# Constants in five packed arrays, zeros stored behind the loads, and a score band in four transfers

## The edit

Packed arrays replace most of the constants' own: first (identity and the two mixing vectors), w_ffn (three weight matrices), few (biases, head mask, scale rows), late (head ones, position bias, masks, gain, output bias), beside w_qkvg and w_out; rows that are the same on all partitions are repeated on the host. Tokens, weights and output are laid out as the chip holds them, 128 rows with all of a partition's data in one piece. The stores of zeros are issued behind all loads. The band is loaded by four transfers of 32 partitions, and waits count them. Where w_out was counted with the late constants, it has a semaphore of its own. The table of places is written out as sums, for the same order. The diff, cut:

```diff
+def spans(*sizes):
+
+    ends = [sum(sizes[:i + 1]) for i in range(len(sizes))]
+    return [(e - n, e) for e, n in zip(ends, sizes)]
+
+
+FEW_AT = spans(DC, DC, DC, H4, D, NO * HC)
+FEW = FEW_AT[-1][1]
+LATE_AT = spans(DC * SUB, NO * H, MASKED * NO, DC, D)
+LATE = LATE_AT[-1][1]
...
         X = sb("X", [P, NT, D])
-        ident = sb("ident_sb", [P, P])
+        first = sb("first_sb", [P, P + 2 * DC])
+        ident, mur, muk = first[:, 0:P], first[:, P:P + DC], first[:, P + DC:P + 2 * DC]
         still = sb("still", [P, P])
 
 
-        wr, wk, wv = (sb(n, [P, DC, D]) for n in ("wr", "wk", "wv"))
-        mur, muk = sb("mur", [P, DC]), sb("muk", [P, DC])
+        w3 = sb("w3", [P, 3, DC, D])
+        wk, wr, wv = (w3[:, i, :, :] for i in range(3))
...
-        att_loads = [
-            (w4[:, :, :], c["w_qkvg"].rearrange("(c p) n -> p c n", p=P)), (bq[:, :], c["q_bias"]),
-            (bk[:, :], c["k_bias"]), (bv[:, :], c["v_bias"].partition_broadcast(P)), (bg[:, :], c["gate_bias"]),
-            (mask4[:, :], c["head_mask"]), (se[:, :], c["scale_rows"])]
-        late_loads = [
-            (ones[:, :, :], c["head_ones"]),
-            (bias[:, 0, :, :].rearrange("p o h -> p (o h)"), c["pos_rows"].partition_broadcast(P)),
-            (mask[:, :, :], c["masks"]), (gn[:, :], c["gain"]),
-            (wo[:, :, :], c["w_out"].rearrange("(c p) n -> p c n", p=P)), (ob[:, :], c["out_bias"].partition_broadcast(P))]
...
-        def band(dram):
-            return bass.AP(dram.tensor, dram.offset, [[SUB * ROW, NSUB], [ROW + H, SUB], [1, NEAR * H]])
+        def band(dram, b):
+            return bass.AP(dram.tensor, dram.offset + SUB * ROW * b, [[ROW + H, SUB], [1, NEAR * H]])
...
-            xv = x_in.rearrange("(t p) d -> p t d", p=P)
-            ov = out.rearrange("(t p) d -> p t d", p=P)
 
             def load_x(g):
                 t, n = X_LOADS[g]
-                sp.dma_start(X[:, t:t + n, :], xv[:, t:t + n, :]).then_inc(x_loaded[g], 16)
+                sp.dma_start(X[:, t:t + n, :], x_in[:, t:t + n, :]).then_inc(x_loaded[g], 16)
 
             load_x(0)
-            sp.dma_start(ident[:, :], c["ident"]).then_inc(S["ident_loaded"], 16)
+            sp.dma_start(first[:, :], c["first"]).then_inc(S["first_loaded"], 16)
+            sp.dma_start(w3[:, 0:2, :, :], c["w_ffn"][:, 0:2, :, :]).then_inc(S["wkr_loaded"], 16)
             load_x(1)
-            for dst, src in ((muk[:, :], c["mu_k"]), (mur[:, :], c["mu_r"])):
-                sp.dma_start(dst, src).then_inc(S["mu_loaded"], 16)
+            sp.dma_start(w3[:, 2, :, :], c["w_ffn"][:, 2, :, :]).then_inc(S["wv_loaded"], 16)
             load_x(2)
-            for dst, src, loaded in ((wk[:, :, :], c["w_k"].rearrange("(c p) n -> p c n", p=P), "wk_loaded"),
-                                     (wr[:, :, :], c["w_r"].rearrange("(c p) n -> p c n", p=P), "wrv_loaded"),
-                                     (wv[:, :, :], c["w_v"].rearrange("(c p) n -> p c n", p=P), "wrv_loaded")):
-                sp.dma_start(dst, src).then_inc(S[loaded], 16)
-            for g in range(3, len(X_LOADS)):
-                load_x(g)
-            for dst, src in att_loads:
-                sp.dma_start(dst, src).then_inc(S["att_loaded"], 16)
-
+            sp.dma_start(w4[:, :, :], c["w_qkvg"]).then_inc(S["att_loaded"], 16)
+            sp.dma_start(few[:, :], c["few"]).then_inc(S["few_loaded"], 16)
+            load_x(3)
+            sp.dma_start(late[:, :], c["late"]).then_inc(S["late_loaded"], 16)
+            sp.dma_start(wo[:, :, :], c["w_out"]).then_inc(S["wo_loaded"], 16)
 
             sp.wait_ge(S["windows_zero"], 1)
...
-            for dst, src in late_loads:
-                sp.dma_start(dst, src).then_inc(S["late_loaded"], 16)
...
-                wait(sp, S[f"near{par}"], by_parity(t) - 16)
+                wait(sp, S[f"near{par}"], NSUB * (by_parity(t) - 16))
...
-                sp.dma_start(flat(lg[:, par, 0:NEAR, :]), band(s_dram[par])).then_inc(S[f"near{par}"], 16)
+                for b in range(NSUB):
+                    sp.dma_start(flat(lg[SUB * b:SUB * (b + 1), par, 0:NEAR, :]), band(s_dram[par], b))\
+                        .then_inc(S[f"near{par}"], 16)
...
-                dve.wait_ge(S[f"near{t % 2}"], by_parity(t))
+                dve.wait_ge(S[f"near{t % 2}"], NSUB * by_parity(t))
...
-                    pool.wait_ge(S["late_loaded"], 16 * len(late_loads))
-                nc.gpsimd.tensor_tensor(X[:, t, :], X[:, t, :], ob[:, :], ALU.add).then_inc(S["ob_added"], 1)
+                    pool.wait_ge(S["late_loaded"], 16)
+                nc.gpsimd.tensor_tensor(X[:, t, :], X[:, t, :], ob, ALU.add).then_inc(S["ob_added"], 1)
...
+        "first": np.concatenate([np.eye(P, dtype=f32), columns(a["ffn_mu_r"]), columns(a["ffn_mu_k"])], axis=1),
+        "w_ffn": np.stack([by_row(a["ffn_W_k"].T), by_row(a["ffn_W_r"].T), by_row(a["ffn_W_v"].T)], axis=1),
+        "w_qkvg": by_row(np.concatenate([a["attn_qkv_w"].T, a["attn_gate_w"].T], axis=1)),
+        "w_out": by_row(a["attn_out_w"].T),
+        "few": np.concatenate([columns(qkv_b[0:D]), columns(qkv_b[D:2 * D]), columns(a["attn_gate_b"]), head_mask,
+                               every_row(qkv_b[2 * D:]), scale_rows.reshape(P, NO * HC)], axis=1),
+        "late": np.concatenate([head_ones.reshape(P, DC * SUB), every_row(a["attn_pos_bias"][order]),
+                                masks.reshape(P, MASKED * NO), columns(np.repeat(a["attn_if_gain"], HD)),
+                                every_row(a["attn_out_b"])], axis=1),
```

More of the change, by code:

```diff
@@ L63, in wait @@
         eng.wait_ge(sem, value)
-STAGES = (
[4 rows of a table removed]
[L75 to L89, removed]
[4 rows of a table removed]
-)
+PLACES = {
[10 rows of a table added]
+    "zero": (236.77,),
+    "f0_end": (238.18, 265.98, 326.79, 355.73, 405.95, 430.58, 463.37, 533.29),
+    "a_stats": (270.98, 302.48, 343.69, 387.31, 428.62, 467.28, 509.42, 549.89),
+    "a_nrm": (281.62, 313.12, 354.33, 397.95, 439.26, 477.92, 520.06, 560.53),
+    "a_norm": (317.71, 349.20, 390.41, 434.03, 475.35, 514.01, 556.14, 596.62),
+    "a_T": (328.27, 359.76, 400.97, 444.60, 485.91, 524.57, 566.71, 607.18),
+    "ob": (328.69, 360.18, 401.39, 445.01, 486.32, 524.98, 567.12, 607.59),
+    "a_xT": (342.42, 373.92, 415.13, 458.75, 500.06, 538.72, 580.86, 621.33),
[3 rows of a table added]
+    "prod": (371.78, 405.42, 448.34, 494.84, 528.19, 567.61, 613.39, 679.45),
+    "vg": (374.86, 406.35, 447.56, 491.18, 532.50, 571.16, 613.29, 653.77),
+    "kbd": (378.14, 409.63, 450.84, 494.46, 535.78, 574.44, 616.57, 657.05),
+    "V": (380.15, 411.64, 452.85, 496.47, 537.79, 576.45, 618.58, 659.06),
+    "scores": (381.07, 412.57, 453.78, 497.40, 538.71, 577.37, 619.51, 659.98),
+    "mask": (383.59, 424.37, 467.80),
+    "gate": (384.79, 416.29, 457.50, 501.12, 542.43, 581.09, 623.23, 663.70),
+    "ssb": (385.99, 417.48, 458.69, 502.31, 543.63, 582.28, 624.42, 664.89),
+    "far": (386.73, 420.38, 463.29, 509.80, 543.14, 582.57, 628.35, 694.40),
+    "vstore": (387.23, 418.72, 459.93, 503.55, 544.87, 583.53, 625.66, 666.14),
+    "sstore": (388.14, 419.63, 460.84, 504.46, 545.78, 584.44, 626.57, 667.05),
+    "fsb": (395.80, 429.45, 472.36, 518.87, 552.21, 591.64, 637.42, 703.47),
+    "farT": (401.40, 435.05, 477.96, 524.47, 557.81, 597.24, 643.02, 709.07),
+    "qs": (405.52, 446.30, 489.74, 528.72, 567.91, 607.99, 652.69, 718.56),
+    "near": (408.12, 439.62, 480.83, 524.45, 565.76, 604.42, 646.56, 687.03),
+    "flg": (410.17, 443.81, 486.72, 533.23, 566.58, 606.00, 651.78, 717.83),
+    "mult": (410.59, 451.37, 494.80, 533.79, 572.97, 613.05, 657.75, 723.62),
+    "bias": (412.99, 453.77, 497.20, 536.19, 575.38, 615.45, 660.15, 726.02),
+    "vload": (413.14, 444.63, 485.84, 529.46, 570.78, 609.44, 651.57, 692.05),
+    "mx": (419.03, 459.81, 503.24, 542.23, 581.42, 621.49, 666.19, 732.06),
+    "sub": (419.97, 460.75, 504.18, 543.17, 582.35, 622.43, 667.13, 733.00),
+    "exp": (428.98, 469.76, 513.19, 552.18, 591.36, 631.44, 676.14, 742.01),
+    "sum": (433.68, 474.46, 517.89, 556.88, 596.07, 636.14, 680.84, 746.71),
+    "rcp": (445.66, 486.44, 529.87, 568.86, 608.05, 648.13, 692.83, 758.69),
+    "p": (448.31, 489.09, 532.52, 571.51, 610.69, 650.77, 695.47, 761.34),
+    "pstore": (450.19, 493.06, 533.64, 575.79, 611.52, 653.45, 738.44, 829.78),
+    "vp": (459.08, 490.58, 531.79, 575.41, 616.72, 655.38, 697.52, 737.99),
+    "fpv": (468.96, 511.83, 552.41, 594.56, 630.30, 672.22, 757.21, 848.56),
+    "ftok": (474.93, 517.80, 558.38, 600.53, 636.26, 678.19, 763.18, 854.53),
+    "pload": (478.65, 521.52, 562.10, 604.25, 639.98, 681.91, 766.90, 858.24),
+    "pv": (519.20, 562.07, 602.66, 644.81, 680.54, 722.47, 807.46, 898.80),
+    "at": (526.37, 569.24, 609.82, 651.97, 687.70, 729.63, 814.62, 905.96),
+    "out": (539.34, 582.21, 622.80, 664.95, 700.68, 742.61, 827.60, 918.94),
+    "x_att": (543.82, 586.69, 627.28, 669.43, 705.16, 747.09, 832.08, 923.42),
```

(86 more changed lines are left out.)

## The program it belongs to

```python
def ffn(x, W_r, W_k, W_v, mu_r, mu_k):
    x_prev = x shifted by one token, zeros first
    xr = mu_r * x + (1.0 - mu_r) * x_prev
    xk = mu_k * x + (1.0 - mu_k) * x_prev
    r = sigmoid(xr @ W_r.T); k = xk @ W_k.T
    return r * (square(relu(k)) @ W_v.T)

def attn(x):                     # 16 heads of 16 channels
    q, k, v = split(x @ qkv_w.T + qkv_b)
    for i, o in enumerate(OFFSETS):   # 0..32, 48, 64, 96, 128, 192, 256, 384
        qk = sum(q * shift(k, o))                    # per head
        lg = qk * inv * (1.0 + qs[..., i]) + pos_bias[i]
        lg = where(pos >= o, lg, -1e30)
    p = softmax(logits)
    out = sum_i p[i] * shift(v, OFFSETS[i]) * if_gain
    return out * sigmoid(x @ gate_w.T + gate_b) @ out_w.T + out_b

x = x + 0.5 * ffn(layernorm(x))
x = x + attn(layernorm(x))
x = x + 0.5 * ffn(layernorm(x))
```

## Baseline

| what | value |
| --- | --- |
| time, median of 3 runs (range) | 202.39 us (202.05 to 202.6) |
| span of the profiled execution, slowest core (core 5) | 200.4 us |
| spans of the eight cores | 191.4 to 200.4 us |
| busy: TensorE, VectorE, GpSimd, ScalarE | 169.3, 151.1, 115.4, 89.6 us |
| GpSimd (line 583) waited for the output bias | 7.6 us, once |
| VectorE (line 442) waited for the band from 50 us on | 6.2 us, in 3 waits |
| loads and stores of one core | 23.59 MB |

### Profiler output for the unedited kernel

The page is one execution under the profiler, slowest core; times in us unless marked ns, Lnnn a source line. Parts: engine busy times, 40 slices in busy tenths (PEclk is TensorE's granted clock), DMA queues, the critical chain, the costliest instruction groups (busy, mean ns, idle before and its releaser), DMA issues.

```text
span 200.4 us, 4438 instructions; the slowest of 8 cores (191.4 to 200.4 us)
## 1 busy us (share of the span) xinstructions
PE 169.3 (84%) x1626; PEld 128.7 (64%) x1626; DVE 151.1 (75%) x277; ACT 89.6 (45%) x233; POOL 115.4 (58%) x132
## 2 busy tenths in 40 slices
PE   7896891499893892599999999998598997999993
PEld 7685791388583581476766667576455673968881
DVE  5659945002879995794999989899988899897333
ACT  2545802749374590266456374445243151321620
POOL 8639607939376878238938948917935714712300
PEclk9999998569999998568888888888678888888888
DMA  4995630024134947776765874968265535401011
GB/s 71 238 276 179 189 115 25 9 108 113 46 121 120 122 123 169 91 172 160 95 185 154 100 215 121 166 144 165 34 193 146 64 107 73 140 1 55 1 54 52
DMA packets 48637, 23.59 MB, mean 118 GB/s; under 512 B 36808, under 2 KB 44584, under 8 KB 48616
## 3 DMA queue, kind: packets, MB, share of 16 engines
q1 hardware_dynamic: 48616, 23.31, 49.9%
HBM read 13.57 MB, written 9.73 MB: 116 GB/s over the span
## 4 chain that ended last, share of the span: by engine, by line
PE 32%; DVE 19%; DMA 18%; SPq 14%; issue 10%; ACT 4%; POOL 1%; DVEq 0%; POOLq 0%
DMA lg<-scores 9%; PE psK L780 4%; PE psV L887 4%; DMA ob<-out_bias 4%; DMA probabilities<-ex 3%; PE psK L768 3%; SPq L281 3%; PE psK L771 3%; SPq L293 3%; DVE xk L397 3%; PE psQ L786 3%; PE psQ L906 3%; DVE sm L473 3%; PE psS L835 2%; DVE ftok L491 2%
## 5 line engine op out<-in xcount | busy, mean ns | idle before, releaser
L559 POOL TENSOR_TENSOR prod<-kT,qT 128x512 f32<-128x512 f32 (+1 forms) x24 | 36.1, 1539 | 6.6 <-ACT qT L659 3.6
L491 DVE TENSOR_REDUCE ftok<-fpv 128x256 f32<-128x1792 f32 x8 | 27.2, 3403 | 0.0
L829 PE MATMUL psS<-kbd,qT 64*32 64x128 f32 x64 | 8.4, 337 | 21.0 <-DVE lg L442 14.2
L572 POOL TENSOR_TENSOR fpv<-Vm,ex 128x512 f32<-128x512 f32 x16 | 19.5, 1238 | 9.1 <-DVE ex L484 9.1
L525 POOL TENSOR_TENSOR f_rstd<-f_mv,mhalf 128x1 f32<-128x1 f32 x16 | 10.8, 672 | 19.6 <-DVE f_mv L378 19.5
L786 PEld LDWEIGHTS psQ<-a_xT,w 128*128 128x128 f32 x128 | 19.2, 237 | 4.2 <-issue 4.2
L406 DVE SCALAR_TENSOR_TENSOR rv<-th,psK 128x256 f32<-128x256 f32 x16 | 6.7, 416 | 19.7 <-PE psK L780 19.7
L786 PE MATMUL psQ<-a_xT,w 128*128 128x128 f32 x128 | 20.7, 329 | 0.6 <-DVE X L506 0.6
L619 ACT ACTIVATE f_xn<-X,f_shift,f_rstd 128x256 f32<-128x256 f32 x16 | 9.6, 602 | 23.2 <-POOL f_shift L527 23.2
L397 DVE SCALAR_TENSOR_TENSOR xk<-dx,muk,f_xT 128x128 f32<-128x128 f32 x32 | 14.2, 485 | 7.0 <-POOL dx L544 7.0
L780 PE MATMUL psK<-wv,ka 128*128 128x256 f32 x64 | 18.8, 421 | 0.7 <-ACT ka L637 0.5
(11 more groups left out here) (84 smaller groups left out, 381.1 us busy)
## 6 DMA issues: line engine op xcount, KB each, us to landing
scores<-ssb SPq DMA_DIRECT2D x8, 512.0 KB, 3.2
pk<-probabilities SPq DMA_DIRECT2D x24, 128.0 KB, 3.4
lg<-scores SPq DMA_DIRECT2D x8, 264.0 KB
probabilities<-ex SPq DMA_DIRECT2D x8, 264.0 KB, 6.0
Vm<-values SPq DMA_DIRECT2D x8, 256.0 KB, 4.0
w<-w_qkvg SPq DMA_DIRECT2D x1, 1024.0 KB, 8.3
probabilities<-pk SPq DMA_DIRECT2D x2, 512.0 KB
values<-V SPq DMA_DIRECT2D x8, 128.0 KB, 2.9
```

The source lines that it names most:

```text
L491: nc.vector.tensor_reduce(ftok[:, t % 2, :], fpv[:, :, :].rearrange("p o d -> p d o"), AX.X, ALU.add).then_inc(S["ftok"], 1)
L559: last = nc.gpsimd.tensor_tensor(prod[:, :, k:k + n, :], keys, qT[:, t % 2, :, :].unsqueeze(2) .to_broadcast([P, DC, n, P]), ALU.mult)
L572: last = nc.gpsimd.tensor_tensor(fpv[:, k:k + n, :].rearrange("p o (h d) -> p o h d", d=HD), src.rearrange("p o (h d) -> p o h d", d=HD), ...
L829: nc.tensor.matmul(psS[q_rows, r, col:col + half], q, flat(kbd[k_rows, 1 - t % 2, ch, P - SUB:P, :]), start=True, stop=True)
```

## Forecast, written ahead of the run

The prediction took SyncE's queue as the bound where the change acts: 202.4 - 7.6 (wait) - 1 (clock) + 1 (load order) - 1.5 - 1 (band) = 192.3 us, stated as 193.0 for the slowest core, range 189.0 to 197.5 us.

## Measured

The edit saved 3.0% of the run time.

The kernel after takes 195.57 us (median of 4 runs, 194.93 to 196.16), beside 202.22 us for the kernel before (median of 4, 201.9 to 202.6): a ratio of 0.970, 95% interval 0.964 to 0.977, or 6.65 us less. Some executions of a program on all eight cores are slower by some per cent, with the cores of one die at a lower granted clock, and the times, ratios and counts of cores here leave them out, except that the kernel with the values first ran in no other way (so it has no ratio), and that the profiles of it and of the band put back to one transfer are such executions, of which only the first 50 us are read.

The account below looks back on a forecast made before the run.

Parts of the forecast that it names:

- The whole wait of 7.6 us goes, and it lies on the chain: GpSimd's first bias addition: the output bias lands before about 20 us, ahead of need at 23.4 us, gaining 7.6 us.
- Up to 1 us in the first 10 us: At the start: first feed-forward weights now stand ahead of the second tokens, costing up to 1 us.
- The band complete after 5 us, the first tile gains 1.5 us, later 1 us: Band load: four transfers complete after 5 us instead of 6.2 to 6.6; first tile gains about 1.5 us, later 1 us.
- Not falling gives back perhaps 1 us: TensorE from 30 to 40 us: without the idle stretch its clock doesn't fall to 0.66, gaining perhaps 1 us.
- the rival that the prediction gave, a lower clock: TensorE, without rest, granted 0.75 for the remaining 160 us: up to 10 us lost, about 203.5 us; chance of slower 0.03.

Follow-up runs that it names:

- the kernel with the values first: The kernel after, with VectorE's first bias addition to the values moved ahead of the mixing it stood behind: 195.9 us (median of 5, 192.69 to 196.62).

## Afterwards

### Why the prediction was right in its total and wrong in its reasons

The prediction was 193.0 us, from 189.0 to 197.5; 195.57 us was measured. The total held, and in part by luck: one term was far too large and others too small, and the errors offset each other. The sum had 7.6 us of its gain from GpSimd's wait for the output bias, 2.5 us from the band (the scores of the near offsets, loaded from DRAM along the diagonal), 1 us from the clock, and 1 us lost to the new order of the loads.

**The main cause is the band's transfer.** Loading the score band by four transfers of 32 partitions, as the only change, took the kernel to 0.982 of its time before (0.971 to 0.993). With everything else changed and the band left in one transfer it took 1.010 (1.004 to 1.016), slower than before; with both, 0.970 (0.964 to 0.977). So the band is worth 1.8% by itself and about 4% with the new constants, and the new constants, in the order of loads that they have here, are worth nothing without it. What they add on top of it, 0.982 to 0.970, is not clear of noise, as the two intervals overlap.

**"The whole wait of 7.6 us goes, and it lies on the chain": this step failed.** The wait did go: GpSimd's first addition of the output bias came 4.7 us earlier on the median of the eight cores, and 8.15 us earlier once the tokens were loaded ahead of the weights again. But the first store of scores came only 1.05 us earlier. A variant with only the late constants issued ahead of the zeros, which left the tokens' loads alone, removed the wait fully (bias addition 8.5 us earlier), and gained 4.25 us at the score store and 1.2% in the end. The rest went into two new waits. First, VectorE's mixing of one feed-forward tile now fell together with GpSimd's products: two instructions that take 0.60 us with no product beside them took 3.18 us, and the value addition, the gate and the copy of the scores stood behind them. Moving the value addition ahead of that mixing brought the score store 2.95 us earlier in the kernel after and 3.5 us in the variant. Second, VectorE then waited for the band: 12.8 us in all on the median core of the variant, beside 6.9 us before. Both hang on the order of the instructions: in the variant with the value addition moved, still with the band in one transfer, these waits were 6.25 us, the last use of the band came 7.4 us earlier than before, and the kernel took 0.974 of its time before (0.958 to 0.991). So most of the removed wait can reach the end once the instruction order is changed too; with the old order 1.2% was left of it.

**"Up to 1 us in the first 10 us" for the new order of the loads: the mechanism was right, the size was off.** The first feed-forward result came 3.85 us later (17.1 to 20.95 us). Tokens ahead of the weights again, with the packed arrays kept, brought it back to 17.5 us, and the kernel took 193.49 us, 0.962 of before (0.950 to 0.974).

**"The band complete after 5 us, the first tile gains 1.5 us, later 1 us": right in kind, mis-sized.** The band took 3.7 us from the first issue, and the time from the first store of scores to the first use of the band fell from 9.45 to 6.45 us, 3.0 us for the first tile. From the first use of the band to the last, 102.9 us passed before and 100.8 us with the band split alone: 2.1 us, twice the forecast, though VectorE was busy 43.42 of 45 us in part of it. A high busy time over a long stretch didn't mean that no wait for the band was left; the waits themselves, 6.9 us on the median core, were the figure to start from, and the split alone took 3.6 us off the time.

**Why four transfers are faster.** The old one ran, by its semaphore increments, on fewer DMA engines. The old transfer's address pattern on the DRAM side has an outermost dimension of 4, each new one of 32. The Trainium skill, in "DMA: Bandwidth & Descriptors", section "Why a DMA increments its semaphore by 16 and not by 1", states that a transfer is spread over the largest number of engines up to 16 that divides the outermost dimension of both sides; that would be 4 engines for the old one and 16 for each new one. The traces agree: they record each increment of the semaphore that a transfer's completion makes. For every band load in one transfer, on all eight cores of the four kernels that have it, there are five: one 0.8 to 1.05 us after the issue, and four when the data has landed (for the first band of the slowest core before, 6.16 to 6.58 us after the issue). For each of the four smaller transfers there are 16. The same 264 KB took 3.7 us instead of 6.57 us in the first bands of the two slowest cores, and 4.3 us instead of 6.2 us as medians over all bands of all cores. How much of this is the number of engines and how much other transfers in flight, no run separates.

**"Not falling gives back perhaps 1 us" for the clock: the fall moved, and with part of the change alone something worse came.** From 30 to 40 us the granted clock is 1.00 instead of 0.66, as forecast, but it now falls to 0.66 from 45 to 50 us, beside the new hole in TensorE's work, and from 100 to 145 us it is 0.77 instead of 0.80 on the slowest core. But with the new constants and the band in one transfer, 70 of 72 core readings had a mean clock under 0.87, and in the variant with only the late constants moved 26 of 32, beside 14 of 40 and 6 of 16 for the kernel before in those series. Such cores are slower: the kernel before had a median span of 198.3 us in them and 195.7 us in the others. The kernel after has 4 of 32. This is the direction of the rival that the prediction gave, a lower clock. The band in four parts goes with fewer such cores, but it is not the only way out of them: the variant with the value addition moved has 4 of 16 with its band in one transfer. Why is open: both the kernel after and the one with its band in one had TensorE busy for over 19 of the 20 us from 20 to 40 us on their slowest cores, and differ behind it. The clock is not the whole gain of the split either: with the band alone split, cores under 0.87 had a median span of 195.1 us instead of 198.3 us, the others 193.4 us instead of 195.7 us.

**The slowest core.** The metric fell by 6.65 us, the last use of the band on the median core by 6.2 us, and the median core's last feed-forward result by 4.75 us (194.25 to 189.5). The rest is that the cores lie closer together, 190.8 to 194.1 us instead of 191.4 to 200.4 us. The prediction had nothing on this, and no run isolated it.

### What to carry to other kernels

A wait on the chain is worth what the next resource behind it leaves: before crediting it in full, ask which instructions will now run side by side (here VectorE's mixing and GpSimd's products) and which transfer then ends last. A transfer that comes back to the chain once a tile deserves its own line in the sum, sized by its waits on all cores, and its duration is to be compared with others of like size. The kernel before had the sign of it: 6.57 us for 264 KB, beside these two kinds of transfer (count, KB each, median us to landing):

```profile
scores<-ssb SPq DMA_DIRECT2D x8, 512.0 KB, 3.2
...
Vm<-values SPq DMA_DIRECT2D x8, 256.0 KB, 4.0
```

When a change has several parts, run them alone: here one part carried the result and the other, alone, was a loss of 1%.

### What the runs showed of the hardware

- Two VectorE instructions of 128x128 elements with two SBUF inputs took 3.18 us beside GpSimd's 128x512 products and 0.60 us with no product beside them.
- 264 KB from DRAM in four transfers of 32 partitions landed in 3.7 us from the first issue; as one transfer it took 6.57 us.
- The one transfer made five increments of its semaphore, four of them at the landing, and each of the four smaller ones 16, on every core.
- The mean granted clock of a core falls into two groups over a whole execution, near 0.83 and from 0.90 up, and the share of cores in the lower one went from 4 of 32 to 70 of 72 with the band's transfer as the only edit between the two kernels, measured in different series.
